# Attention scores from 54-row stacks, two heads one above the other in the 128 partitions

**Trace summary.** The page is one execution under the profiler, slowest core; times in us unless marked ns, Lnnn a source line. Parts: engine busy times, 40 slices in busy tenths (PEclk is TensorE's granted clock), DMA queues, the critical chain, the costliest instruction groups (busy, mean ns, idle before and its releaser), DMA issues. The chain is left out here.

```text
span 2163.2 us, 27098 instructions
## 1 busy us (share of the span) xinstructions
PE 1948.3 (90%) x8488; PEld 1299.6 (60%) x8488; DVE 1271.5 (59%) x2111; ACT 855.8 (40%) x1247; POOL 384.6 (18%) x408
## 2 busy tenths in 40 slices
PE   3999996999999599998699999789999985999998
PEld 1777774555555377776477777544444432777776
DVE  6555556556553555655655555467676655655555
ACT  3433342445445344333343343215464563433433
POOL 5000004323230500000600000222232306100000
PEclk8999997899999799999699999869999997999999
DMA  4000003111110300000300000121121204000000
GB/s 150 1 1 1 0 0 92 48 42 48 37 50 3 110 1 1 0 0 26 107 1 1 1 0 0 41 57 44 35 50 34 49 3 133 1 10 11 0 10 10
DMA packets 37484, 65.34 MB, mean 30 GB/s; under 512 B 14240, under 2 KB 15152, under 8 KB 37296
## 3 DMA queue, kind: packets, MB, share of 16 engines
q1 hardware_dynamic: 29200, 54.83, 8.9%
q0 software_dynamic: 8192, 9.47, 1.7%
HBM read 33.04 MB, written 2.10 MB: 16 GB/s over the span
## 5 line engine op out<-in xcount | busy, mean ns | idle before, releaser
L76 PE MATMUL pair_b<-x_hi,f_w_hi 128*128 128x512 f32 x992 | 412.8, 416 | 0.0
L614 DVE TENSOR_TENSOR f_hidden<-f_hidden,pair_b 128x512 f32<-128x512 f32 x248 | 170.2, 686 | 392.2 <-PE pair_b L78 347.4
L458 ACT ACTIVATE f_hidden<-pair_b 128x512 f32<-128x512 f32 x248 | 148.3, 598 | 623.3 <-PE pair_b L78 622.9
L77 PE MATMUL pair_b<-x_lo,f_w_hi 128*128 128x512 f32 x992 | 394.0, 397 | 0.0
L78 PE MATMUL pair_b<-x_hi,f_w_lo 128*128 128x512 f32 x992 | 392.7, 396 | 0.0
L1231 DVE TENSOR_REDUCE a_neg_max<-pair_a 128x1 f32<-128x512 f32 (+3 forms) x512 | 293.8, 586 | 76.4 <-PE pair_a L892 51.1
L1108 ACT ACTIVATE a_probs<-pair_b 128x1024 f32<-128x1024 f32 (+3 forms) x256 | 218.3, 859 | 188.5 <-PE pair_b L907 100.7
L889 PE MATMUL pair_a<-a_k_stack,a_q_stack 96*128 96x512 f32 (+3 forms) x512 | 228.5, 456 | 34.9 <-DVE a_neg_max L1231 15.5
L76 PEld LDWEIGHTS pair_b<-x_hi,f_w_hi 128*128 128x128 f32 x992 | 190.5, 192 | 55.9 <-issue 14.2
L76 PE MATMUL pair_a<-f_hid_hi,f_w_hi 128*128 128x512 f32 x496 | 212.4, 428 | 11.9 <-ACT f_hid_hi L430 6.6
L77 PEld LDWEIGHTS pair_b<-x_lo,f_w_hi 128*128 128x128 f32 x992 | 190.5, 192 | 46.1 <-issue 7.7
(11 more groups left out here) (140 smaller groups left out, 2547.3 us busy)
## 6 DMA issues: line engine op xcount, KB each, us to landing
f_raw<-in_ffn SPq DMA_DIRECT2D x62, 384.0 KB, 3.8
a_q_stack<-a_qk_hi SPq DMA_DIRECT2D x256, 36.0 KB
a_k_stack<-a_qk_hi SPq DMA_DIRECT2D x128, 36.0 KB
a_k_stack<-a_qk_lo POOLq DMA_DIRECT2D x128, 36.0 KB, 2.0
a_k_stack<-a_qk_hi POOLq DMA_DIRECT2D x128, 36.0 KB, 2.0
a_q_stack<-a_qk_lo SPq DMA_DIRECT2D x128, 36.0 KB
x<-in_x SPq DMA_DIRECT2D x4, 512.0 KB, 6.2
a_probs<-in_wqk SPq DMA_DIRECT2D x4, 512.0 KB, 4.5
```

What stands on the lines that cost most here:

```text
L76: pe.matmul(out, w_hi, x_hi, start=start, stop=False)
L77: pe.matmul(out, w_hi, x_lo, start=False, stop=False)
L458: act.activation(act_g[k % 2], psg[k % 2], ACT.Silu).then_inc(act_made, 1)
L614: dve.tensor_tensor(act_g[k % 2], act_g[k % 2], psu[k % 2], ALU.mult).then_inc(up_used, 1)
```

**Timings so far.**

| what | value |
|---|---|
| median time | 2159.81 us |
| span of the profiled execution | 2163.2 us |
| TensorE (PE) busy, whole span | 1948.3 us, 90% |
| causal attention, slots, 384 to 700 us: PE / VectorE / ScalarE busy | 298.06 / 172.31 / 146.11 us of 316, granted clock 0.95 |
| other attention, slots, 1458 to 1790 us: PE / VectorE / ScalarE busy | 305.03 / 216.00 / 185.91 us of 332, granted clock 0.98 |
| L889, maxima, matmuls | x512, 228.5 us, mean 456 ns |
| L904, score pairs, matmuls | x512, 173.8 us, mean 411 ns |

**Task.**

```python
# first attention (causal); the second has no bias and no mask
q, k, v = (proj(Wq, bq), proj(Wk, bk), proj(Wv, bv))
scores = jnp.einsum('bhqd,bhkd->bhqk', q, k) / jnp.sqrt(jnp.float32(HD))
bias = _alibi_slopes(H)[None, :, None, None] * distances[None, None, None, :]
scores = jnp.where(causal, scores + bias, jnp.finfo(scores.dtype).min)
attn = jax.nn.softmax(scores, axis=-1)
ctx = jnp.einsum('bhqk,bhkd->bhqd', attn, v)
return ctx.transpose(0, 2, 1, 3).reshape(b, s, d) @ Wo + bo
```

**Modification.** The three products' rows are packed without gaps into 54 rows. The first two heads of a group stand in partitions 0 to 53 of the stack, the other two in partitions 64 to 117. A score pair takes one head of each half, and the two masks of a causal pair follow after both scores. The order of the heads in the maxima alternates between the halves. The row of the maxima is no longer written to the second product's rows (its partner in k is zero); the writes of the maxima become four DMAs where there were three. The two memsets of the stacks are gone.

```diff
-STACK = 96
+HALF = 64
+STACK = 3 * ROWS
...
-MAX_STACKED = 16 * 3
+MAX_STACKED = 16 * 4
...
-        stack = [sb(f"{n}_stack", [STACK, G, HG, S], F32R) for n in "qk"]
+        stack = [sb(f"{n}_stack", [P, G, 2, S], F32R) for n in "qk"]
...
-        def stack_group(eng, which, rows, g, done):
-
-            for row in rows:
-                src = {0: qk_hi, 32: (qk_hi, qk_lo)[which], 64: (qk_lo, qk_hi)[which]}[row]
+        def rows_of(half, term=0, count=STACK):
+
+            return slice(HALF * half + ROWS * term, HALF * half + ROWS * term + count)
+
+        def stack_group(eng, which, terms, g, done):
+            for term in terms:
+                src = (qk_hi, (qk_hi, qk_lo)[which], (qk_lo, qk_hi)[which])[term]
                 for j in range(HG):
-                    eng.dma_start(stack[which][row:row + ROWS, g, j].bitcast(F32),
+                    eng.dma_start(stack[which][rows_of(j // 2, term, ROWS), g, j % 2].bitcast(F32),
                                   src[32 * j:32 * j + ROWS, which, g % 2].bitcast(F32)).then_inc(done, 16)
+
+        def head_of(n):
+
+            return n // 2 % 2 + 2 * (n % 2)
...
-                    for row, src in ((0, max_hi), (32, max_hi), (64, max_lo)):
-                        sp.dma_start(stack[0][row:row + 1, g].bitcast(F32), src[:].bitcast(F32)
-                                     ).then_inc(max_stacked, 16)
+                    for term, src in ((0, max_hi), (2, max_lo)):
+                        for half in range(2):
+                            sp.dma_start(stack[0][rows_of(half, term, 1), g].bitcast(F32),
+                                         src[2 * half:2 * half + 2].bitcast(F32)).then_inc(max_stacked, 16)
...
-                for which in range(2):
-                    pool.memset(stack[which][:].bitcast(F32), 0.0).then_inc(set_up, 1)
...
-                    q, j = n // HG, n % HG
+                    q, j = n // HG, head_of(n)
...
-                    ins = pe.matmul(out[:, 0:end], stack[0][:, g, j, q * P:(q + 1) * P], stack[1][:, g, j, 0:end],
-                                    start=True, stop=not causal)
+                    rows = rows_of(j // 2)
+                    ins = pe.matmul(out[:, 0:end], stack[0][rows, g, j % 2, q * P:(q + 1) * P],
+                                    stack[1][rows, g, j % 2, 0:end], start=True, stop=not causal)
...
                     for half in range(2):
-                        j = 2 * pair + half
-                        out = ps_b[u % 2][:, half]
-                        ins = pe.matmul(out[:, lo:S], stack[1][:, g, j, k * P:(k + 1) * P],
-                                        stack[0][:, g, j, lo:S], start=True, stop=not causal)
-                        if causal:
-                            ins = pe.matmul(out[:, lo:lo + P], mask[:, 0], mask[:, 2], start=False, stop=True)
+                        rows = rows_of(half)
+                        ins = pe.matmul(ps_b[u % 2][:, half, lo:S], stack[1][rows, g, pair, k * P:(k + 1) * P],
+                                        stack[0][rows, g, pair, lo:S], start=True, stop=not causal)
+                    if causal:
+                        for half in range(2):
+                            ins = pe.matmul(ps_b[u % 2][:, half, lo:lo + P], mask[:, 0], mask[:, 2], start=False,
+                                            stop=True)
...
-                                        probs[:, (2 * k + j // 2) % PROBS, j % 2, lo:S], start=(k == 0),
+                                        probs[:, (2 * k + j % 2) % PROBS, j // 2, lo:S], start=(k == 0),
```

More of the change, by code:

```diff
@@ L721, in attention_phase @@
         w_split = sem("w_split")
-        set_up = sem("set_up")
         bias_made = sem("bias_made")
@@ L792, in _ @@
                         sp.dma_start(dst[:], dram[src]).then_inc(loaded, 16)
-                sp.wait_ge(set_up, 2)
                 def stack_qk(g, groups):
@@ L799, in stack_qk @@
                     stack_group(sp, 1, (0,), g, sync_stacked[g % 2])
-                    stack_group(sp, 0, (0, 32, 64), g, sync_stacked[g % 2])
+                    stack_group(sp, 0, (0, 1, 2), g, sync_stacked[g % 2])
                 def stack_max(m, g):
                     sp.wait_ge(max_lo_made, m + 1)
-                    for row, src in ((0, max_hi), (32, max_hi), (64, max_lo)):
-                        sp.dma_start(stack[0][row:row + 1, g].bitcast(F32), src[:].bitcast(F32)
-                                     ).then_inc(max_stacked, 16)
+                    for term, src in ((0, max_hi), (2, max_lo)):
+                        for half in range(2):
+                            sp.dma_start(stack[0][rows_of(half, term, 1), g].bitcast(F32),
+                                         src[2 * half:2 * half + 2].bitcast(F32)).then_inc(max_stacked, 16)
                 def chunk(b, last):
@@ L840, in stack_k @@
                     pool.sem_inc(parts_ready, 1)
-                    stack_group(pool, 1, (32, 64), g, pool_stacked[g % 2])
-                pool.wait_ge(set_up, 2)
+                    stack_group(pool, 1, (1, 2), g, pool_stacked[g % 2])
                 for g in range(G):
```

**Forecast.** The prediction took TensorE to bound both attention layers. Its terms, 134 + 9 - 18 - 20 - 5, summed to +100 us, giving 2260 us, range 2175 to 2315.

**After the run.** The kernel now needs 5.1% more time.

The changed kernel takes 2270.93 us (median of 4 runs, 2265.75 to 2272.45) against 2160.71 us: the ratio is 1.051 (95% interval 1.049 to 1.053). The span of the profiled execution grows by 104.6 us, to 2267.8 us.

| part | before, us | after, us | difference |
|---|---|---|---|
| start to the first causal pair | 385.5 | 387.6 | +2.1 |
| causal pairs, first to last | 311.8 | 408.3 | +96.5 |
| to the first pair of the other layer | 761.2 | 757.5 | -3.7 |
| pairs of the other layer | 326.0 | 335.6 | +9.6 |
| to the end | 378.7 | 378.8 | +0.1 |

A forecast was written before the change was run, and what follows sets the result against it.

The forecast's parts named there:

- A change of height costs about 0.19 us: Causal layer: each switch between 54-row and 128-row matmuls was to cost about 0.19 us, read from a 48-row matmul, L342.
- 134 us for 704 changes: Causal slots: 5.5 changes of matmul height in each of 128 slots, at 0.19 us each, were to add 134 us.
- an array that had to empty: At each change of matmul height: as if the array had to empty and weights could not load ahead, about 0.19 us.
- save 18 us in the causal layer: Causal score pairs: running side by side in two halves was to save 0.14 us in each of 128 slots, 18 us.
- at most 15 in the other: Other attention layer: pairs side by side could save 29 us; 15 us was kept because weight loads already wait for VectorE.
- A part of the cost, 20 us, falls into waits for VectorE: Causal layer: part of the cost of height changes was to fall into existing waits for VectorE, -20 us.
- The other layer comes out at -5 us: Other attention layer: the 15 us kept, mostly given back to 128-row projections and transposes between slots, net -5 us.
- The start of the causal layer, +9 us for 24 maxima: Start of the causal layer: 24 maxima with two changes of matmul height each were to add 9 us.

**Why the prediction was right in the whole, and wrong in its terms.**

The kernel became slower by 110 us, where about 100 were forecast, because the causal layer mixes two heights of matmul: 54-row scores and 128-row masks. That is the main cause, and it is shown. With 64-row masks put into the old kernel, where scores have 96 rows, its causal pairs rise from 311.8 to 484.2 us and the kernel to 2337.26 us. With the masks made 64 rows high in the changed kernel, so that nothing within a slot but the attend changes the height, the causal pairs fall from 408.3 to 309.9 us and the kernel to 2181.34 us. These two kernels leave out half of each mask's rows and mask with -1. With the true masks and only the order altered, so that the masks of a slot stand together, the causal loss shrinks from 96.5 to 41.4 us.

**A change of height costs about 0.19 us: the mechanism held, the size failed.** The prediction took it from the feed-forward layer, where going to a 48-row matmul and back cost 0.39 us. Of these, 0.11 us lie one step later, between two 128-row matmuls. The weights there are not loaded ahead: the loads of the 48-row matmul and of the one behind it start with their matmuls (52.71 and 53.14 us), where that of the 128-row one before them starts 0.24 us ahead (52.16 and 52.40). In the causal slots one change costs 0.11 us at full clock (five of them stretched 0.55 us to 1.11 in the old kernel with 64-row masks). So its 134 us for 704 changes would have been 77. What the prediction put as an array that had to empty shows in the records so: at a change the next matmul starts only when the one ahead is within 0.07 or 0.08 us of its modelled end. By the starts and durations of the earlier trace rows the 48-row matmul begins 0.08 us before the modelled end of the one ahead of it, and the one behind it 0.07 us before its end, where a 128-row matmul begins 0.16 us before the end of another. In the causal slots of the changed kernel a 128-row mask starts 0.37 us after the start of a 54-row score of 384 columns that lasts 0.44 us, so 0.07 us before its end; in the kernel before it started 0.27 us after a 96-row one of 0.42 us, 0.15 us before its end. In the old kernel with 64-row masks it is 0.07 us again, for a mask behind a score (565.73 us) and a score behind a mask (565.89 us).

**The fall of the clock was not in the sum.** The granted clock of the causal pairs went from 0.95 to 0.76, a mean of stretches at a granted clock of 1.00 (545.20 to 546.90 us) and at 0.50 (572.65 to 575.38 us). One kind of slot takes 1.35 us before, 1.70 us after at full clock and 2.73 us after at half the clock. Another, with narrower tiles, went from 1.01 to 1.42 us at full clock. By these two the slots alone lose about 0.38 us each, 49 us for 128 (an estimate), which leaves the other half of the 96.5 us for the clock. A second estimate gives the clock some 60 us: mean clocks of 0.76 and 0.95 put 0.48 of the time after and 0.10 of that before at half the clock, where a slot takes 2.73 us instead of 1.70. This term that was left out and the change that was priced too high cancel: that the total came so near was luck.

What takes the clock down is only partly settled. Changes of height are enough to do it: with 64-row masks in the old kernel, with 96-row scores and nothing side by side, it fell to 0.72. But their number alone does not order the runs: it was 0.88 with none within the slot, 0.84 with two or three, and with five or six 0.76 where the pair runs side by side and 0.71 where it doesn't. And in the layer without masks the clock was 0.98 in both kernels with 96-row scores, and 0.86 to 0.91 in all four with 54-row scores. So the 54-row scores, or the few changes at attends and projections that they bring there, lower it as well. In the changed kernel it fell while TensorE showed as busy throughout (6.00 of 6 us from 412 to 418 us at 0.99, and again from 418 to 424 us at 0.50). No run held the clock fixed.

**The pairs run side by side and save 18 us in the causal layer and at most 15 in the other: the overlap is there, and the 18 us fit at full clock.** With the two heads of a pair put in the same half, the step from a pair to its masks is longer by 0.10, 0.12 and 0.23 us at 128, 256 and 512 columns and full clock, about 0.15 us on average, 19 us for 128 slots (an estimate), and by 0.31 us at 384 columns and half the clock. That kernel took 61.8 us longer than the changed one, 41.3 of them in the causal pairs and 26.8 in the other layer's, as its clock fell further too (to 0.71 and 0.86).

**A part of the cost, 20 us, falls into waits for VectorE: about half of it did.** In the causal pairs TensorE's idle time fell from 15.8 to 4.4 us, so 11 us of longer work fell into gaps. The waits from which the 20 us were taken, those of the maxima's weight loads, did not shrink (15.5 us before and 14.3 us after in the same 240 us). Most of them had not held up TensorE: over all causal pairs before, these weight loads waited 19.3 us for the maxima, the matmuls themselves 5.4 us. It is the gain that ends in such waits: with the masks made 64 rows high, TensorE was busy only 277.9 of 309.9 us, 18 us less than before, its maxima's matmuls waited 16.3 us for VectorE, and the layer ended just 1.9 us earlier.

**The other layer comes out at -5 us: failed, it lost 9.6.** In it nothing but the attend, projections and transposes changes the height. Two slots with an attend took 3.41 us before and 3.30 after, at full clock, and not 0.46 us less: the next maximum waits 0.54 us for VectorE. The timeline of PE before, and then in the changed kernel:

```profile
1605.75 0.50 PE L889 MATMUL pair_a<-a_k_stack,a_q_stack 96*128 96x512 f32 x1
1606.08 0.62 PE L904 MATMUL pair_b<-a_q_stack,a_k_stack 96*128 96x512 f32 x2
1606.54 0.98 PE L889 MATMUL pair_a<-a_k_stack,a_q_stack 96*128 96x512 f32 x2
...
1609.16 0.50 PE L889 MATMUL pair_a<-a_k_stack,a_q_stack 96*128 96x512 f32 x1
```

```profile
1701.31 0.50 PE L891 MATMUL pair_a<-a_k_stack,a_q_stack 54*128 54x512 f32 x1
1701.31 0.72 PE L905 MATMUL pair_b<-a_q_stack,a_k_stack 54*128 54x512 f32 x2
1701.65 0.39 PE L891 MATMUL pair_a<-a_k_stack,a_q_stack 54*128 54x512 f32 x1
1702.59 0.49 PE L891 MATMUL pair_a<-a_k_stack,a_q_stack 54*128 54x512 f32 x1 [0.54 <-DVE a_neg_max L1234]
...
1704.61 0.50 PE L891 MATMUL pair_a<-a_k_stack,a_q_stack 54*128 54x512 f32 x1
```

That is 0.11 us for 16 such double slots of a sequence, about 1.8 us. The first sequence shows it: 92.1 us before, 90.0 after, both at a clock of 0.94. In the other three the clock went from 1.00 to 0.94, 0.91 and 0.86, and they took 2.6, 4.1 and 5.1 us more. So a small gain is overrun by the clock; why it falls there stays open.

**The start of the causal layer, +9 us for 24 maxima: too large**, +2.1 us to the first pair. No part of the span shows the dropped memsets or the fourth transfer of the maxima by themselves.

**What to carry to other kernels.**

Before packing rows to run two matmuls side by side, look at the neighbours on TensorE: count the changes of height per round (0.11 us each here) before counting what the overlap saves, and make the neighbours fit, or put those of one height together. Even that did not make the packing pay here: with masks of a fitting height the kernel still took 1.010 of the time before. Where TensorE's freed time only ends in a wait for the engine that empties its results, the overlap gives next to nothing (3.41 to 3.30 us here). Read the granted clock beside every busy time: here it made about half of the causal layer's loss or somewhat more (an estimate).

**What the runs showed of the hardware.**

The halves of the array proceed independently here, beyond the pair that was meant: in the layer without masks a matmul of the pair starts together with the maximum that stands ahead of it (1701.31 us both), so that the four score matmuls of a slot have all started within 0.34 us, where the first and the last of them started 0.79 us apart before. By the halves they read it should be the pair's second head that overtakes its first, but this trace doesn't name which of the two it is. The changed kernel with 64-row masks shows such overtaking by its lines. Its program has the maximum, the maximum's mask, both scores of the pair and then the pair's two masks; the timeline of PE has one of the pair's masks (530.04 us) ahead of the maximum's mask and of the pair's other score (530.12 us):

```profile
529.74 0.50 PE L891 MATMUL pair_a<-a_k_stack,a_q_stack 54*128 54x512 f32 x1
529.75 0.44 PE L906 MATMUL pair_b<-a_q_stack,a_k_stack 54*128 54x384 f32 x1
530.04 0.23 PE L911 MATMUL pair_b<-a_mask 64*128 64x128 bf16 x1
530.08 0.23 PE L895 MATMUL pair_a<-a_mask 64*128 64x128 bf16 x1
530.12 0.42 PE L906 MATMUL pair_b<-a_q_stack,a_k_stack 54*128 54x384 f32 x1
530.39 0.23 PE L911 MATMUL pair_b<-a_mask 64*128 64x128 bf16 x1
```

So one half goes through its score and its mask while the other is still at the maximum.

Weight loads of the two halves ran at the same time. In a causal slot of the changed kernel the two loads of a pair take 0.19 us together (from 545.72 us), and 0.29 us in the kernel that has both heads in one half (from 557.68 us). In the layer without masks they take 0.29 us in the changed kernel (from 1701.31 us, where a maximum's load of 0.18 us starts too), and 0.42 us in the kernel before (from 1573.85 us). The busy time of the weight loads in the pairs of the layer without masks fell from 152.32 to 123.39 us for the same 1349 loads. A weight load also ran beside a matmul of the same rows: in the feed-forward layer of the kernel before, a 128-row matmul starts at 53.48 us and goes on to the next after 0.23 us, and the 128-row weight load of that next one, 0.19 us long, starts at 53.48 us too.
